# Moving LN2 among the next sequence's maxima, another order around QKV, two gate-up banks at the end: a fused adaLN attention and MoE kernel on one core

## The chip, the cores and the metric

One NeuronCore of a Trainium2 chip. The metric is the device time of one launch in microseconds (us).

## What is computed

For each of 16 sequences (512 tokens of 256 channels) an adaLN block, cut to what matters:

```python
mod = (silu(c) @ wmod) -> sa, ca, ga, sb, cb, gb      # ga, gb at least 0.25 in size
h = layernorm(x) * (1 + ca) + sa                      # LN1
q, k, v = h @ qkv_w.T + qkv_b                         # 16 heads of 16, rope on q and k
x = x + ga * (softmax(q k^T / 4) v @ proj_w.T + proj_b)
h = layernorm(x) * (1 + cb) + sb                      # LN2
y_e = silu(h @ w_gate[e]) * (h @ w_up[e]) @ w_down[e] # 16 experts, top 4 of 2 groups of 4
x = x + gb * (sum over 4 chosen experts of weight * y_e + shared expert, 256 wide)
```

## The kernel before

All work is in one program with an order written out by hand. It runs `ITERS` = 20 turns `b` of `POS` = 16 places `e` (L49, L106); every engine walks the same places, each with its own list of what it does in one (`iteration` at L642 POOL, L792 ACT, L1117 PE, L1529 DVE, L484 SP, the queue of most DMAs). The engines meet only at semaphores, and each works its list strictly in order.

**Attention of sequence b is in turn b.** Places 0 to 5 (`MAX_SLOTS`) compute row maxima of the scores. An item is two matmuls of 512 columns into two of the four score banks (`max_item`, L1004). Of 32 items DVE reduces 8 straight from the bank (`maximum`, L1252), and ACT copies 24 to bf16 (`copy_pair`, L744), which DVE folds four at a time one place later (`fold`, L1265, L1269). The banks go round in pairs, so an item waits for the reader of the item two before it. In place 6 (`QKV_SLOT`) PE computes q and k of the next sequence into all four score banks (`qk`, L855 to L857), and in place 7 (`V_SLOT`) v (`v_proj`, L1076 to L1078), into banks 0 and 1 once `rope(b + 1, 0)` has read q from them. DVE applies rope (six instructions for q, six for k, L1356, L1364, L1367) and adds v's bias (`v_bias`, L1373). Rope writes into `on`, two buffers that serve q and k in turn. ACT and POOL split them into three bf16 parts (`part_copies`, L773; `remainders`, L557), and rope of k waits until q's parts are done (`s_pp`). SP writes the parts out and reads them back stacked (`write_parts`, `stack`).

Places 8 to 12 hold the 16 groups of four exponentials (`EXP_GROUPS`): four score matmuls (L1028) into banks 0 to 2, four exponentials on ACT (L755), and one group later the product with v (`times_v`, L1040) into bank 3, called `O`. After every fourth group DVE divides (`norm`, L1299 to L1310). The next product may overwrite `O` only after the first instruction of `norm`, the transpose L1299. In its list DVE does `norm` "early" in a place when the place's first group starts a new quad of heads, and "late", behind the router's work, when a later one does. The router of sequence b-1 is in places 8 and 9 (`group_scores`, then `group_ranks` and `pick_experts`, L1433 to L1465), and LN1 of sequence b+2 in places 9 to 12.

Places 13 to 15 end the sequence (`TAIL` = 13): in 13 the last product, `norm` and the projection (L1088), evacuated by ACT (L778). In 14 PE turns it back (L1097), DVE adds the residual (L1382) and takes LN2's statistics (L1315 to L1320), and POOL computes rstd (L561). In 15 DVE normalises the rows (`ln_rows`, L1326), PE turns them (`turn_half`, L1047) into score banks 2 and 3, ACT evacuates them as `hf` (`h_evac`, L761), and POOL modulates the rows for the router's scatter (L568, L571). The next turn's second item waits for `h_evac`.

**The experts' steps lie between.** A step is 256 tokens: gate and up projections into the bank `GU` (`gate_up`, L883), tanh on ACT (L695), two products on DVE (`gated`, `times_up`, L1207, L1213), turned into bank `I` (`turn_inner`, L920), copied by ACT (`inner_out`, L718), `down` into bank `Y` (L937), and out of it (`result_out`, ACT L726 or DVE L1227) to DRAM. Places 4 to 7 hold the shared expert's four steps of sequence b-1, all others (from turn 3, place 3) the 192 routed steps: 24 for each of eight pairs of sequences. Before a routed `gate_up` PE reads two experts' addresses into registers (`value_load`, L877). The next step's tokens are turned one place ahead (`turn_tokens`, L904, bank `T`, only if the next place holds a routed step) and copied by ACT (L701) or DVE (L1219). In the order of PE in a place:

```python
gate_up(b, e); items or group; turn_tokens(next); down(previous); ...; turn_inner(b, e); rest
```

`gate_up` waits until both products of the step before have left `GU` (L870). Turns 16 to 19 hold only 39 routed and 4 shared steps, and the router of the last pair. From turn 17 on places 4 to 7 are empty.

POOL scatters a pair's rows by expert (32 indirect DMAs, L586), later gathers the results (32 more, L607, two to a group of 128x512) and weighs and adds them itself (L620 to L628), then adds each quarter to the output in DRAM (L632). For the last pair this comes after everything else (L682).

## Time and profile before

| | |
|---|---|
| median of 3 runs | 2784.41 us (2780.08 to 2790.0) |
| profiled execution | 2782.14 us, its span 2780.3 us |
| PE, DVE, ACT, POOL busy | 77%, 56%, 48%, 41% of the span |
| full turns 4 to 15 | 608.65 to 2451.45 us, 153.6 us each |
| turns 16 to 19 | 2451.45 to 2687 us |
| last gathers | 2686.95 to 2780.3 us |

"Busy" is the time in which an engine runs an instruction. In a timeline a line is one instruction or several of one kind ("x4"): start, duration, engine, line of the kernel, tiles written and read. In brackets stands the idle time of the engine before it and what ended that. "Issue" means that the engine waited for nothing that the profile shows. A turn's bounds are the starts of its first `gate_up`.

### The profile page before, as it was taken

How to read it: one execution, taken by the hardware profiler on the slowest of the kernel's cores; microseconds unless marked ns; L12 is line 12 of the kernel's file. 1: busy time of each engine (PE TensorE's matmuls, PEld its weight loads, DVE VectorE, ACT ScalarE, POOL GpSimd, SP SyncE). 2: the span in 40 equal slices, each digit the busy share in tenths (PEclk: the TensorE clock that was granted, in tenths of full speed). 3: DMA queues.
4: the chain of work that ended last, by engine and by line, in shares of the span. 5: the costliest groups of instructions: out<-in, count | busy, mean ns of one | idle time of the engine just before them, and what ended most of it. 6: DMA issues, size and time to landing. Idle time of an engine off the chain costs nothing.

```text
span 2780.3 us, 34141 instructions
## 1 busy us (share of the span) xinstructions
PE 2141.8 (77%) x10104; PEld 1171.7 (42%) x10104; DVE 1546.4 (56%) x3292; ACT 1331.2 (48%) x2335; POOL 1136.4 (41%) x996
## 2 busy tenths in 40 slices
PE   3678776888878888888878888888878888877740
PEld 2123132444444544444454545444544545455530
DVE  5636564646574665647565665646575655453320
ACT  0464554555555555555546555455555555521100
POOL 1010115100524734273515734373516634455847
PEclk7587787999999999999989999999999999989985
DMA  3554415151725445362626344362627244335532
GB/s 110 155 133 145 71 39 131 58 116 46 176 73 129 113 109 151 77 149 73 175 62 146 96 124 137 90 150 71 165 69 161 75 127 121 84 108 160 159 91 57
DMA packets 229405, 311.36 MB, mean 112 GB/s; under 512 B 28384, under 2 KB 205024, under 8 KB 222320
## 3 DMA queue, kind: packets, MB, share of 16 engines
q1 hardware_dynamic: 95856, 137.16, 20.8%
q10 hardware_dynamic: 100096, 96.49, 11.7%
q0 software_dynamic: 33280, 75.53, 11.0%
q8 instruction: 93, 1.52, 0.2%
q14 instruction: 80, 0.66, 0.1%
HBM read 170.08 MB, written 138.48 MB: 111 GB/s over the span
## 4 chain that ended last, share of the span: by engine, by line
PE 51%; DVE 17%; issue 12%; POOL 10%; ACT 6%; DMA 3%; SPq 0%; DVEq 0%; POOLq 0%; ACTq 0%
PE GU L883 16%; PE S L1004 7%; PE S L1028 7%; PE S L1040 6%; PE Y L937 5%; ACT pt L744 3%; DVE pt L1265 3%; DMA gat<-ys,idx 3%; POOL gat L607 3%; DVE mx L1252 2%; PE T L904 1%; POOL on L557 1%; PE S L1088 1%; PE I L920 1%; POOL acc L624 1%
## 5 line engine op out<-in xcount | busy, mean ns | idle before, releaser
L755 ACT ACTIVATE pt<-S 128x512 f32<-128x512 f32 x1024 | 548.0, 603 | 165.6 <-PE S L1028 157.5
L883 PE MATMUL GU<-w_s,hT 128*128 x1536 | 452.2, 446 | 137.7 <-issue 111.0
L1207 DVE SCALAR_TENSOR_TENSOR ff<-ff,GU 128x256 f32<-128x256 f32 x256 | 107.4, 420 | 669.6 <-ACT ff L695 668.3
L744 ACT ACTIVATE pt<-S 128x1024 bf16<-128x1024 f32 x384 | 385.1, 1028 | 96.4 <-PE S L1004 88.5
L883 PEld LDWEIGHTS GU<-w_s,hT 128*128 128x128 f32 x1536 | 321.9, 219 | 244.9 <-issue 198.8
L1004 PE MATMUL S<-ks,qs 96*128 96x512 bf16 x1024 | 342.4, 440 | 96.3 <-ACT pt L744 49.3
L557 POOL TENSOR_TENSOR on<-on,parts 128x512 f32<-128x512 f32 x64 | 73.6, 1162 | 757.1 <-ACT parts L773 757.1
L607 POOL DMA_INDIRECT gat<-ys,idx x256 | 260.1, 1016 | 276.7 <-DMA ys<-yst 181.6
L1028 PE MATMUL S<-qs,ks 98*128 98x512 bf16 x1024 | 331.9, 402 | 43.8 <-ACT pt L755 31.8
L695 ACT ACTIVATE ff<-GU 128x256 f32<-128x256 f32 x256 | 97.9, 383 | 474.6 <-PE GU L883 474.3
L1265 DVE TENSOR_TENSOR pt<-pt 128x2048 bf16<-128x2048 bf16 (+3 forms) x384 | 316.6, 825 | 9.9
L586 POOL DMA_INDIRECT hs<-rows,idx x256 | 251.5, 983 | 167.3 <-DVE idx L1504 84.2
L1040 PE MATMUL S<-pt,v_s 128*32 128x512 f32 x2048 | 282.0, 619 | 11.3 <-DVE nrm L1299 11.3
L937 PE MATMUL Y<-w_s,inT 128*128 (+1 forms) x1024 | 263.9, 386 | 1.7 <-ACT inT L718 1.7
L1028 PEld LDWEIGHTS S<-qs,ks 98*128 98x128 bf16 x1024 | 96.3, 99 | 362.8 <-ACT pt L755 296.1
L1004 PEld LDWEIGHTS S<-ks,qs 96*128 96x128 bf16 x1024 | 89.0, 105 | 281.4 <-ACT pt L744 146.5
L1252 DVE TENSOR_REDUCE mx<-S 128x2 f32<-128x1024 f32 x128 | 156.3, 1221 | 90.8 <-PE S L1004 90.6
L718 ACT ACTIVATE inT<-I 128x256 f32<-128x256 f32 x256 | 98.1, 383 | 226.9 <-PE I L920 226.5
L920 PE MATMUL I<-ident,ff 128*128 128x128 f32 x512 | 108.0, 293 | 126.2 <-DVE ff L1213 121.3
L937 PEld LDWEIGHTS Y<-w_s,inT 128*128 128x128 f32 x1024 | 183.6, 194 | 32.7 <-issue 14.2
L561 POOL TENSOR_TENSOR rstd<-ve,mhalf 128x4 f32<-128x4 f32 x32 | 33.3, 1041 | 359.2 <-DVE ve L1320 359.0
L773 ACT ACTIVATE parts<-on 128x512 bf16<-128x512 f32 x128 | 78.4, 627 | 163.0 <-DVE on L1367 134.6
(167 smaller groups left out, 2999.9 us busy)
## 6 DMA issues: line engine op xcount, KB each, us to landing
ys<-yst ACTq DMA_DIRECT2D x192, 256.0 KB, 2.5
hin<-hs ACTq DMA_DIRECT2D x176, 256.0 KB
part_rows<-parts SPq DMA_DIRECT2D x64, 384.0 KB, 2.6
qs<-part_rows SPq DMA_DIRECT2D x192, 128.0 KB
ks<-part_rows SPq DMA_DIRECT2D x192, 128.0 KB
hs<-yst SPq DMA_DIRECT2D x8, 1536.0 KB, 14.3
xl<-x SPq DMA_DIRECT2D x16, 512.0 KB, 4.6
xa<-x SPq DMA_DIRECT2D x16, 512.0 KB, 3.8
```

The lines of the kernel that those rows point to most:

```text
L586: pool.indirect_dma_start(hs[p % 2], at, rows[:, j // TOPK, :], None).then_inc(s_sc[j // (GATHERS // 2)], 16)
L607: pool.indirect_dma_start(gat[:, g % 2, t, :], None, ys[p % 2], at).then_inc(s_gt[g % 2], 16)
L744: act.activation(tiles_b[e % 2][:, 2 * j:2 * j + 2, :], S4[:, lo:lo + 2, :], ACT.Copy).then_inc(s_ra, 1)
L755: act.activation(pt[:, g % 2, j, :], S[s % 3], ACT.Exp, scale=SM_SCALE).then_inc(s_ex, 1)
L883: mm = pe.matmul(GU[:, t * C:(t + 1) * C], tokens[t][c], w_s[:, bass.ds(weights_at[n][t] + c * C, C)], start=(c == 0), stop=(c == CT - 1))
L920: mm = pe.transpose(I[:, t * P:(t + 1) * P], ff[n % 2][:, t, :], ident[:, :])
L937: mm = pe.matmul(Y[:, t * C:(t + 1) * C], inT[m % 2][:, t * P:(t + 1) * P], w_s[:, bass.ds(weights_at[m][t] + 2 * C, C)], start=(m == term ...
L1004: mm = pe.matmul(banks[j], qs[0:ROWS, h, q * P:(q + 1) * P], ks[0:ROWS, h, :], start=True, stop=True)
L1028: pe.matmul(S[s % 3], ks[0:ROWS + SHIFT_ROWS, h, kt * P:(kt + 1) * P], qs[0:ROWS + SHIFT_ROWS, h, :], start=True, stop=True).then_inc(s_st, 1)
L1040: mm = pe.matmul(O[32 * j:32 * j + 32, :], v_s[:, b % 2, kt, h * VW:h * VW + 32], pt[:, g % 2, j, :], start=(kt == 0), stop=(kt == TT - 1))
L1252: dve.tensor_reduce(mx[:, 2 * k:2 * k + 2], S4[:, lo:lo + 2, :], AX.X, ALU.max, negate=True).then_inc(s_rd, 1)
L1265: dve.tensor_tensor(tiles[:, :, 0:n], tiles[:, :, 0:n], tiles[:, :, n:2 * n], ALU.max).then_inc(s_fo, 1)
```

## The change

1. **LN2.** The projection and all behind it move on: `TAIL` is 14 (last product and `norm`), `PROJ` 15 (projection, its evacuation, turning back, residual). LN2 of sequence b is in turn b+1: statistics in place 0, rows in 1 (DVE), turned into bank `T` in places 2 and 3 (PE, then ACT), modulated at 4 (POOL). The second maxima item now waits only for the residual. In turn 16 it is places 0 to 2.
2. **Groups** of exponentials are 3, 3, 3, 3, 2, 2 in places 8 to 13. `ROWS_SLOT` goes to (5, 9), `STACK_SLOT` to (11, 14).
3. **QKV.** The last fold is cut in two: two steps ahead of `gated` in place 6, the rest behind rope of k in place 7. Rope of k is in place 7, behind `gated`. q's second part copies on ACT are in place 7, behind `tokens_out`. v's bias goes through the projection into its bias (8 small matmuls at the start), and ACT copies v out (2 instructions of 128x512).
4. **Tokens and results.** Below turn 16 ACT copies all tokens; DVE empties the bank of results in places 8 to 13.
5. **The end.** From turn 16 on gate-up alternates between `GU` and score bank 0, and the inner half of a step (`turn_inner`, `inner_out`, `down`) comes one place later. Empty shared places hold routed steps (`ITERS` = 19). Router and base slots of turn 16 move.
6. **Last gathers.** POOL only issues them, one tile each into the eight row buffers; DVE multiplies and adds in one instruction per tile.

```diff
-ROWS_SLOT = (4, 8)
+ROWS_SLOT = (5, 9)
-EXP_GROUPS = {8: 4, 9: 3, 10: 3, 11: 3, 12: 3}
+EXP_GROUPS = {8: 3, 9: 3, 10: 3, 11: 3, 12: 2, 13: 2}
-TAIL = 13
-STACK_SLOT = (10, 13)
+TAIL, PROJ = 14, 15
+STACK_SLOT = (11, 14)
-    return (4, 5, 8, 9, 10, 10, 11, 12) if b < NB else (0, 1, 1, 2, 3, 3, 3, 4)
+    return (4, 5, 8, 9, 10, 10, 11, 12) if b < NB else (3, 4, 4, 4, 5, 5, 6, 6)
+def second_norm(b):
+    return (1, 2, 3) if b < NB else (0, 1, 2)
+def base_slots(b):
+    return (6, 8) if b < NB else (7, 8)
+def inner_of(b, e):
+    be = (b, e) if b < NB else position_before(b, e)
+    return be if be in STEP and (be[0] >= NB) == (b >= NB) else None
+        gate_ups = (GU[:, :], S[0])
# POOL
+            def last_gather(j):
...
+                if j >= PT:
+                    pool.wait_ge(s_lw, j - PT + 1)
+                at = bass.IndirectOffsetOnAxis(ap=idx[:, (NPAIR - 1) % 3, j:j + 1], axis=0)
+                pool.indirect_dma_start(rows[:, j % PT, :], None, ys[(NPAIR - 1) % 2], at).then_inc(s_lgt[j % PT], 16)
-                        scatters = {4: range(GATHERS)}
+                        scatters = {6: range(GATHERS)}
+                    if 1 <= b <= NB and e == 0:
+                        rstd(b - 1, s_ln2, ve2, rstd2, s_rstd2)
+                    if 1 <= b <= NB and e == second_norm(b)[2] + 1:
+                        modulate(b - 1)
# ACT
+            def v_out(n):
+                for i in range(2):
+                    act.wait_ge(s_v, 2 * n + i + 1)
+                    act.activation(v_heads[n % 2][i][:, :, :, 0:HD],
+                                   S[i].rearrange("p (t h d) -> p t h d", t=2, h=H), ACT.Copy).then_inc(s_vb, 1)
+                    if e == PROJ and attends:
+                        proj_evac(b, 0)
+                        proj_evac(b, 1)
...
+                    if b >= NB and inner:
+                        inner_out(*inner)
                     if turned is not None:
-                        if not on_vector(b, e):
+                        if b < NB:
                             tokens_out(turned)
...
+                    if e == V_SLOT and more:
+                        part_copies(b + 1, 0, 1)
+                        v_out(b + 1)
+                    if b < NB and inner:
+                        inner_out(*inner)
...
+                    if 1 <= b <= NB and e in second_norm(b)[1:]:
+                        h_evac(b - 1, second_norm(b)[1:].index(e))
# PE
-                    pe.wait_ge(s_fd, 2 * n)
+                    pe.wait_ge(s_fd, 2 * n if b < NB else 2 * n - 2)
-                    pe.wait_ge(s_he2, 2 * b)
+                    pe.wait_ge(s_rs, 2 * b)
                     if step:
                         gate_up(b, e)
+                    if b >= NB and inner:
+                        turn_inner(*inner)
...
+                    if e == PROJ and attends:
+                        projection(b, 0)
+                        projection(b, 1)
...
+                    if 1 <= b <= NB and e in second_norm(b)[1:]:
+                        turn_h2(b - 1, second_norm(b)[1:].index(e))
# DVE
+                    if e == QKV_SLOT and attends:
+                        fold(b, last_fold, (0, 1))
                     if step:
                         gated(b, e)
                         times_up(b, e)
                     if e == QKV_SLOT and more:
                         rope(b + 1, 0)
+                    if e == V_SLOT and more:
+                        rope(b + 1, 1)
+                    if e == V_SLOT and attends:
+                        fold(b, last_fold, (2, 3, 4))
+                        split_maxima(b, 1)
+                    if 1 <= b <= NB and e == second_norm(b)[0] and e:
+                        second_rows(b - 1)
...
+                    if 1 <= b <= NB and e == 0:
+                        dve.wait_ge(s_rs, 2 * b)
+                        ln_stats(b - 1, xa, st2, mv2, ve2, s_ln2)
...
-                    if e == QKV_SLOT and more:
-                        rope(b + 1, 1)
-                    if e == V_SLOT and more:
-                        v_bias(b + 1)
+            def last_weigh(j):
...
+                dve.wait_ge(s_lgt[j % PT], 16 * (j // PT + 1))
...
+                dve.scalar_tensor_tensor(total, got, w, total, ALU.mult, ALU.add).then_inc(s_lw, 1)
```

## Rows read from the trace of the kernel before

**Rows 1.** Twelve turns: length, busy PE, PEld, DVE, ACT, POOL, clock, DMA

```profile
608.65:2451.45 1842.80, 1530.16 (x7472) 860.55 (x7473) 1106.22 (x2352) 1009.37 (x1781) 815.03 (x708) 0.93 0.44 113
```

**Rows 2.** Timeline of PE, end of turn 13 and start of turn 14

```profile
2139.70 1.98 PE L1088 MATMUL S<-on,pw_s 128*128 128x512 f32 x4 [1.69 <-DVE on L1310]
...
2155.44 1.97 PE L1047 MATMUL S<-ident,rows 128*128 128x128 f32 x8 [3.11 <-DVE rows L1326]
2157.20 3.62 PE L883 MATMUL GU<-w_s,hT 128*128 x8
```

**Rows 3.** Timeline of PE, one turn later, and end of turn 0

```profile
2308.92 1.09 PE L1047 MATMUL S<-ident,rows 128*128 128x128 f32 x8 [1.56 <-DVE rows L1326]
2310.65 3.24 PE L883 MATMUL GU<-w_s,hT 128*128 x8 [0.63 <-issue]
...
197.04 1.97 PE L1047 MATMUL S<-ident,rows 128*128 128x128 f32 x8 [5.57 <-DVE rows L1326]
```

**Rows 4.** Timeline of DVE: LN2's statistics, second maximum of place 0

```profile
2149.04 1.41 DVE L1315 BATCH_NORM_STATS2 st<-xa 128x6 f32<-128x256 f32 x4
...
2164.29 1.23 DVE L1252 TENSOR_REDUCE mx<-S 128x2 f32<-128x1024 f32 x1 [1.00 <-PE S L1004]
```

**Rows 5.** Groups by line: LN2's rows on DVE, its evacuation on ACT

```profile
L1326 DVE TENSOR_SCALAR rows<-xa,mv,rstd 128x256 f32<-128x256 f32 x64 | 24.0, 436 | 29.6 <-POOL rstd L561 29.6
...
L761 ACT ACTIVATE hf<-S,modB 128x512 f32<-128x512 f32 x32 | 23.1, 773 | 75.7 <-PE S L1047 75.7
```

**Rows 6.** Timeline of places 7 and 8 in turn 14

```profile
2221.72 0.60 ACT L701 ACTIVATE hT<-T 128x512 f32<-128x512 f32 x1 [2.93 <-PE T L904]
...
2217.70 3.71 POOL L557 TENSOR_TENSOR parts<-on,parts 128x512 bf16<-128x512 f32 x2
...
2228.58 0.69 PE L920 MATMUL I<-ident,ff 128*128 128x128 f32 x2 [6.89 <-DVE ff L1213]
2230.07 3.78 PE L883 MATMUL GU<-w_s,hT 128*128 x8 [0.80 <-issue]
```

**Rows 7.** Timeline of place 9, turn 14: router (first, last), PE

```profile
2253.06 0.22 DVE L1433 TENSOR_TENSOR tmp<-tmp 128x64 f32<-128x64 f32 x1
...
2257.18 0.22 DVE L1465 SCALAR_TENSOR_TENSOR comb<-tmp,rc 128x64 f32<-128x64 f32 x1
...
2250.80 1.03 PE L937 MATMUL Y<-w_s,inT 128*128 x4
...
2252.41 1.06 PE L1040 MATMUL S<-pt,v_s 128*32 128x512 f32 x8
```

**Rows 8.** Timeline of PE, place 10 of turn 13

```profile
2108.06 0.65 PE L1047 MATMUL T<-ident,xl 128*128 128x128 f32 x4 [2.03 <-DVE xl L1326]
...
2110.32 1.93 PE L1040 MATMUL S<-pt,v_s 128*32 128x512 f32 x8 [0.95 <-DVE nrm L1299]
```

**Rows 9.** Timeline of PE and ACT: steps of turn 17

```profile
2591.87 1.99 PE L883 MATMUL GU<-w_s,hT 128*128 x8 [1.62 <-issue]
...
2593.89 0.38 ACT L695 ACTIVATE ff<-GU 128x256 f32<-128x256 f32 x1 [3.23 <-PE GU L883]
...
2595.24 0.44 PE L920 MATMUL I<-ident,ff 128*128 128x128 f32 x2
...
2596.73 1.99 PE L883 MATMUL GU<-w_s,hT 128*128 x8 [1.05 <-DVE hT L1219]
...
2558.29 1.99 PE L883 MATMUL GU<-w_s,hT 128*128 x8 [1.09 <-DVE hT L1219]
...
2565.26 1.99 PE L883 MATMUL GU<-w_s,hT 128*128 x8 [1.03 <-DVE hT L1219]
```

**Rows 10.** Timeline of POOL: first two of the last gathers, last store

```profile
2686.95 1.09 POOL L607 DMA_INDIRECT gat<-ys,idx  x1 [35.91 <-DMA ys<-yst]
2688.33 0.98 POOL L607 DMA_INDIRECT gat<-ys,idx  x1 [0.30 <-issue]
...
2771.69 1.34 POOL L632 DMA_DIRECT2D out<-acc  x1 [0.54 <-POOL acc L628]
```

More of the change, by code:

```diff
@@ L78 @@
 SHARED_POS = range(4, 8)
-ROUTED_POS = [e for e in range(POS) if e not in SHARED_POS]
-BASE_SLOT = (6, 8)
 FIRST_STEP = (3, 3)
@@ L92, in router_slots, with schedule @@
 def router_slots(b):
[L95 to L107 removed]
+    return (4, 5, 8, 9, 10, 10, 11, 12) if b < NB else (3, 4, 4, 4, 5, 5, 6, 6)
[3 more added lines that the diff above has]
+    return (6, 8) if b < NB else (7, 8)
+def schedule():
+    steps, routed = {}, 0
+    for b in range(ITERS):
+        for e in range(POS):
+            if e in SHARED_POS and b <= NB:
+                if b:
+                    steps[b, e] = ("shared", 4 * (b - 1) + SHARED_POS.index(e))
+            elif (b, e) >= FIRST_STEP and routed < PAIR_STEPS * NPAIR:
+                steps[b, e] = ("routed", routed)
+                routed += 1
+    assert routed == PAIR_STEPS * NPAIR
+    return steps
+ITERS = NB + 3
+STEPS = schedule()
+def step_at(b, e):
+    return STEPS.get((b, e))
+ORDER = list(STEPS)
 STEP = {be: n for n, be in enumerate(ORDER)}
@@ L349, in build @@
         s_fin = [sem(f"s_fin{i}") for i in range(2)]
+        s_lgt = [sem(f"s_lgt{i}") for i in range(PT)]
+        s_lw, s_lq = sem("s_lw"), sem("s_lq")
         def later(b):
@@ L681, in _ @@
                 iteration(b)
-            gathers(NPAIR - 1, range(GROUPS_G + 1))
+            for quarter in range(4):
+                for j in range(QUARTER_OPS * quarter, QUARTER_OPS * (quarter + 1)):
+                    last_gather(j)
+                if quarter:
+                    last_out(quarter - 1)
+            last_out(3)
         @block.scalar
@@ L846, in _ @@
                 part_copies(0, t, 1)
+            v_out(0)
             for b in range(ITERS):
@@ L886, in gate_up @@
                 mm.then_inc(s_gu, 1)
-            turned = {"tokens": 0, "halves": CT, "logits": 0}
+            turned = {"tokens": 0, "halves": CT, "logits": 0, "second": 0}
             def turn_bank_free():
@@ L1180, in _ @@
                               c_silu[:, c * NB:(c + 1) * NB], start=(c == 0), stop=(c == CT - 1))
+            pe.wait_ge(s_const, 16 * CONST_DMAS)
+            for k in range(CT):
+                for c in range(CT):
+                    pe.matmul(S[3][:, k:k + 1], pw_s[:, c, k * P:(k + 1) * P], vb_s[:, c:c + 1],
+                              start=(c == 0), stop=(c == CT - 1))
             for bank, lo, hi in ((GU, 3 * C, 5 * C), (Y, 5 * C, 6 * C)):
@@ L1253, in maximum, with fold @@
                                   negate=True).then_inc(s_rd, 1)
-            def fold(b, e):
+            def fold(b, e, steps=range(FOLD_STEPS)):
                 k = steps_of_folds * b + FOLD_STEPS * e
                 tiles = tiles_b[e % 2]
-                dve.wait_ge(s_ra, ring_act * b + FOLDED * (e + 1))
-                n = N
-                for step in range(FOLD_STEPS - 1):
-                    n //= 2
+                if 0 in steps:
+                    dve.wait_ge(s_ra, ring_act * b + FOLDED * (e + 1))
+                for step in steps:
+                    n = N >> min(step + 1, FOLD_STEPS - 1)
+                    if step == FOLD_STEPS - 1:
+                        break
                     if step:
@@ L1266, in fold @@
                                       ALU.max).then_inc(s_fo, 1)
+                if FOLD_STEPS - 1 not in steps:
+                    return
                 dve.wait_ge(s_fo, k + FOLD_STEPS - 1)
@@ L1651, in _ @@
                                        ALU.add))
+            step(dve.tensor_tensor(pb_s[:, :], pb_s[:, :], S[3][:, 0:CT], ALU.add))
             g = tab[:, :, GA:GA + 2]
```

165 lines of the change are left out of this document (85 added, 80 removed).

## Prediction

> **What bounds the kernel now.** I read the timeline by engine first, cut at the starts of the gate-ups, then the busy time by stretch, then the chain of waits. Twelve of the sixteen turns take 1842.80 us; in them PE is busy for 1530.16 us, DVE for 1106, ACT for 1009, POOL for 815, and PE's granted clock is 0.93 [rows 1]. PE's work is what a turn is long for, and a change pays if it takes waits or low clock from PE. The reader should see four kinds of them. At the end of a turn PE waits for the projection's input (1.69 us) and for LN2's rows (3.11 us), and then runs at the lower of its two levels: the gate-up takes 3.62 us where it takes 1.99 us elsewhere [rows 2]. After an even turn the wait is 1.56 us and the gate-up 3.24 us; in turn 0, with no routed steps between, the wait is 5.57 us [rows 3]. At the end of place 7 PE waits 6.89 us for `gated`, which stands behind rope of k on DVE, and the next gate-up takes 3.78 us [rows 6]. In place 10 it waits 2.03 and 0.95 us [rows 8]. In the late turns a step takes 4.86 us (2591.87 to 2596.73), of which gate-up is 1.99 [rows 9]. The last 93.35 us (2686.95 to 2780.3) are POOL's alone [rows 10].
>
> **The change, part by part.** The sum is made against the profiled execution, 2782.14 us, that is its span of 2780.3 and 1.8 around it; it lies 2.3 us below the median of the runs, 0.1%, so no correction. There are 13 turns with routed steps (3 to 15), 3 without, and the late ones.
>
> *End of a turn.* The projection is a place later than its `norm`, so the 1.69 goes; LN2 no longer stands before the maxima, so the 3.11 goes; with them the low clock, 3.62 - 1.99 = 1.6 for the gate-up and 1.97 - 1.09 = 0.9 for the turning [rows 2, 3]. That is 7.3 after an odd turn. After an even one 1.56 + 1.25 = 2.8 [rows 3]. Mean 5.0. Against it: in place 0 the statistics (1.41, and five short instructions, some 0.5) come between the two maxima that DVE reduces itself, and there DVE had only 1.00 idle [rows 4], so the last item is 1.0 late. Gain 4.0. The evacuation of the projection now stands ahead of tokens and results on ACT in place 15; it is ready in PE's shadow, so nothing.
>
> *LN2 in places 1 to 3.* The rows (4 x 0.436 = 1.7 on DVE, in place 1 ahead of the maximum) and two evacuations (0.77 each on ACT, ahead of two copies) [rows 5]. All on the path would be 3.3, all in idle time 0. DVE has idle time before `gated` in these places, ACT while a gate-up runs; I take 0.9. POOL's rstd is now behind the last eight scatters or a group of gathers; they end, by the pace of 1.3 us each, before the statistics do. The modulation moves to place 4, needed only by the scatter in place 11, so nothing.
>
> *QKV.* `gated` no longer waits for rope, so the 6.89 goes. Late next is the third score bank, which rope of k must have read. Its chain: ACT takes the tokens at 2221.72 and is free at 2222.3, copies q's second part (0.65), POOL makes its remainder in 3.71 / 2 = 1.85 [rows 6], until 2224.9, and rope of k (2.1 per half) ends at 2229.1. Without the move the third score matmul came at about 2234.5 (gate-up from 2230.07, 3.6 us to the first, two more at half speed). Gain 5.4, less 1.0 because PE stops for 4 us after two score matmuls and then runs at the lower level for a while: 4.4. v's copies (two of 0.6) are on ACT behind those of q, done at 2224.7, ahead of need; v's bias leaves DVE. The first two fold steps ahead of `gated` in place 6 cost nothing as long as PE is in its 5.8 us of q and k.
>
> *Groups.* With three groups in place 8 the first product of heads 4 to 7 falls to the third group of place 9, and its `norm` is now "late", behind 4.35 us of router (2253.06 to 2257.4). From the start of `down` in place 9 (2250.80), DVE needs 1.2 to its result, 0.9 for that and the maxima's copy, 4.35 for the router, 0.7 for the transpose: 7.1. PE needs 0.9 for `down`, 0.2 for turning the maxima, 1.9 for a group (scores 0.9, product 1.0), 0.2 and 0.65: 3.8 [rows 7]. **A new wait of 3.3 us**, with about 2.0 of low clock behind it, as after the 3.11 [rows 2]. Bounds: 0 if DVE is early, 7 if all of it is unhidden. I take 5.3. In place 10 `norm` is no longer needed within the place, and the tokens' copy (0.7) has left DVE, so most of 2.03 + 0.95 and its low clock go after odd turns (3.0) and the 0.95 after even ones [rows 8]: 2.0. Copying tokens on ACT falls into the gap between its two first groups, where it waits for PE; nothing.
>
> Per turn: 4.0 - 0.9 + 4.4 - 5.3 + 2.0 = 4.2, times 13 is **55**.
>
> *Turns 0 to 2.* The end of a turn gives 5.57 and the slow turning, some 8 [rows 3], of which LN2's 3.5 us on DVE between maxima, where PE is not the bound, come back: 4.5. QKV gives its 4.4. The router's wait isn't there, as DVE has no results to take out. 9 x 3 = **27**.
>
> *Late steps.* The step before empty places took 7.0 (2558.29 to 2565.26) against 4.86 [rows 9]; there are two such, 4. Two banks let the gate-up start without `times_up`, but in the new order `down` needs `inner_out`, which stands on ACT behind the tanh of the same place: tanh at 2.02 after the gate-up's start [rows 9], copy until 2.83, `down` released at 2.97. The next gate-up comes some 1.5 after the last release in front of it (2595.24 to 2596.73 [rows 9]), time for the two register reads and their dispatch. With four matmuls between I take 4.6 for a step, so 0.25 x 39 = 10. Bounds: 0, and 1.5 x 39 = 58 if PE's work (3.4) alone counted. The router of turn 16 and its LN2: 4, bounds -5 and 10. Together **18**.
>
> *Last gathers.* 32 issues of 0.98 + 0.30 [rows 10] are 41.0, three stores between them 1.64 each, 4.9; then landing, DVE's multiply-add, the gate and the store some 5.5, and as before 7.3 from the last store's issue to the end (2773.03 to 2780.3). 58.7 for 93.35: **35**. DVE needs about 0.5 per tile and keeps up. If a gather took twice its issue in the queue, 0 would be left.
>
> Sum: 55 + 27 + 18 + 35 = 135, so **2647 us**.
>
> **The rivals.** *DVE comes in time for the late `norm`*, or the wait hides another one: 13 x 5.3 = 69 more, 2578 us. For it: DVE is only 60% busy in a turn [rows 1]. Against it: the order is strict, and nothing else stands between. Chance 0.20.
>
> *The clock stays up.* A granted 0.93 is 14% of the time at 1.2 GHz, so 7% or 10.7 us of a turn lost [rows 1]; my sum takes 1.9 of it back and adds 3. If the low stretches came only from the waits that go, and the new ones were too short, 13 x 11.8 = 153 more: 2494 us. Against it: PE still stops 4 us in place 8, and low stretches are also found between maxima. Chance 0.07. The Trainium skill (TensorE: Matmul & The Clock Gate, "What's actually happening") has the throttled level as the default, which activity releases; by that rule each wait removed gives back more than itself. The trace agrees for the two waits of rows 2 and 6.
>
> *The loop gives nothing.* The maxima places are held by ACT and DVE, so LN2 costs its 3.3 there and the second maximum its 1.0, and QKV's gain ends in the same bank: 13 x 4.2 and half of the 27 are lost, 2715 us. Chance 0.15.
>
> *Slower.* POOL is in order, and LN2's rstd is now in place 0. If it came a block of eight scatters late (10 us), DVE would stand in place 1 with `gated`'s successors, maxima and folds behind it, and PE behind the banks. The other terms (80 us) are eaten from 6.2 us net per turn on, that is 10.4 beyond my sum: 2790 us. Against it: after the change the scatters no longer wait for rstd and end earlier. Chance 0.04.
>
> *It doesn't do what it says:* the waits return elsewhere in all stretches, within 0.3% of before (what a measurement of this kernel can tell from no change). Chance 0.02.
>
> **How the numbers follow.** The forecast, with its own range of 2600 to 2695, has 0.52. The range of 2560 to 2722 takes in the first rival and the third, each with some of its own spread left out (0.87 less 0.07). Faster by over 0.3%: 0.94; within: 0.02; slower: 0.04.
>
> **What would show it.** Right: no wait of PE for `gated` in place 7, one of about 4 us for a score bank in place 8; a wait of about 3 us for the transpose L1299 before a product in place 9, with the router in front of that on DVE; maxima right after the first gate-up of a turn; late steps of 4.6 us; 59 us from the first last gather to the end. Wrong: an average turn under 146 or over 153 us, a PE wait for rope longer than before, or POOL's rstd ending DVE's idle time in place 1.

## The result and the profile after

The changed kernel takes 2635.43 us (median of 4 runs, 2634.26 to 2637.43) beside 2782.51 us for the kernel before on the same chip: ratio 0.9468, 95% interval 0.9448 to 0.9488. The forecast was 2647. The profiled run took 2634.74 us, its span 2632.9, the mean granted clock 0.907 (before 0.889).

First the busy time of the same twelve turns, 4 to 15 (columns as in [rows 1]):

```profile
564.50:2355.61 1791.11, 1526.76 (x7462) 864.30 (x7473) 1085.13 (x2261) 1040.29 (x1850) 815.94 (x709) 0.93 0.44 117
```

PE does the same work at the same 0.93, in 51.7 us less: what went is waiting. Turn 4 starts 44.1 us earlier (608.65 to 564.50). From turn 16 to the start of the last step there are 211.5 us for 226.4, and from the first last gather to the end 55.3 for 93.35. With 1.3 us lost between these two stretches, 44.1 + 51.7 + 14.8 + 38.0 - 1.3 = 147.3, the difference of the spans (147.4).

Then the timelines that answer to the rows of before. PE at the end of turn 13 [rows 2]:

```profile
2053.87 3.60 PE L1172 MATMUL S<-on,pw_s 128*128 128x512 f32 x8
...
2059.86 1.99 PE L958 MATMUL GU<-w_s,hT 128*128 x8
2061.68 1.03 PE L1081 MATMUL S<-ks,qs 96*128 96x512 bf16 x4
```

Neither of the two waits is left, the gate-up takes 1.99 us, and maxima follow it at once. Places 7 and 8 of turn 14, PE [rows 6]:

```profile
2132.42 0.38 PE L997 MATMUL I<-ident,ff 128*128 128x128 f32 x2
2133.35 1.99 PE L958 MATMUL GU<-w_s,hT 128*128 x8 [0.56 <-ACT hT L767]
2135.43 0.59 PE L1105 MATMUL S<-qs,ks 98*128 98x512 bf16 x2
2139.37 0.61 PE L1105 MATMUL S<-qs,ks 98*128 98x512 bf16 x2 [3.35 <-DVE on L1460]
```

`gated` no longer holds PE; the third score bank does, 3.35 us, until rope of k has read it (L1460). Place 9, the end of the router on DVE, the late `norm` and PE [rows 7]:

```profile
2159.82 0.23 DVE L1551 SCALAR_TENSOR_TENSOR comb<-tmp,rc 128x64 f32<-128x64 f32 x1
2160.08 0.72 DVE L1392 STREAM_TRANSPOSE nrm<-S 128x512 f32<-128x512 f32 x1
...
2160.85 1.66 PE L1117 MATMUL S<-pt,v_s 128*32 128x512 f32 x8 [2.62 <-DVE nrm L1392]
2162.44 0.61 PE L1105 MATMUL S<-qs,ks 98*128 98x512 bf16 x1
2162.84 2.76 PE L958 MATMUL GU<-w_s,hT 128*128 x8
```

The new wait stands where it was looked for, 2.62 us, with 0.6 + 0.8 of low clock behind it (1.66 for 1.06, 2.76 for 1.99). Two late steps [rows 9], and the first and last of the last gathers with the last store [rows 10]:

```profile
2562.69 1.99 PE L958 MATMUL GU<-w_s,hT 128*128 x8 [0.56 <-DVE hT L1308]
...
2565.51 1.13 PE L1014 MATMUL Y<-w_s,inT 128*128 x4 [0.18 <-ACT inT L784]
2567.15 1.99 PE L958 MATMUL S<-w_s,hT 128*128 x8 [0.51 <-DVE hT L1308]
...
2577.60 1.08 POOL L693 DMA_INDIRECT rows<-ys,idx  x1 [22.07 <-DMA ys<-yst]
...
2619.84 0.95 POOL L693 DMA_INDIRECT rows<-ys,idx  x1 [0.30 <-issue]
...
2624.19 1.25 POOL L699 DMA_DIRECT2D out<-acc  x1 [2.03 <-DVE acc L1631]
```

Late steps take 4.46 and 4.51 us in turn (median of the 26 in turns 17 and 18: 4.51, before the change 4.91). The most useful reading cuts PE's timeline at the starts of the gate-ups. Mean length of each place over turns 4 to 14, in us (e2, e4, e5, e6, e8 and e10 are runs below):

```
place    0    1    2    3    4    5    6    7    8    9   10   11   12   13   14   15   turn
before 10.0  8.4  8.8  6.4  8.4  7.0  9.3 13.6 15.0 11.4 12.5 10.6 10.4  9.5  4.9  8.6  154.7
after   9.3  9.9  8.4  6.5  8.6  9.3 11.2  6.0 15.4 14.2 11.8 10.7  7.8  7.9  5.1  7.8  150.0
e1      9.2  9.8  8.5  6.4  8.8  9.6 11.5  6.0 15.3 12.6 12.7 10.5  7.9  7.8  5.0  7.8  149.4
e2      9.3 11.1  8.4  6.5  8.4  7.5 10.1  6.0 18.6 14.3 11.3 10.7  7.9  7.9  5.1  7.9  150.9
e4      9.3 10.1  8.8  6.5  8.8  9.0 10.8  6.0 17.2 12.9 12.6  8.1  7.8  7.8  5.1  7.8  148.9
e5      9.8  9.8  8.7  6.4  8.4  7.7 10.5  6.0 16.2 14.3 11.7 10.5  7.9  7.9  5.1  7.8  148.7
e6      9.1  9.8  8.5  6.5  8.6  9.0 11.1  6.0 15.1 14.0 12.0 12.7 10.5  5.0  4.9  8.0  150.7
e8      9.7 10.4  9.0  6.4  8.6  9.3 10.8 14.3 12.5 13.6 12.6 10.7  7.9  7.9  5.1  7.8  156.5
e10     9.2  9.4  8.8  6.5  8.4  7.6 10.4  6.0 17.9 12.8 13.4  8.2  7.9  7.8  5.1  7.9  147.4
```

The reader should see three things that the total hides: places 5 and 6 grew by 4.2 us, which no step of the forecast has; place 9 grew by 2.8; and places 12 to 15 are shorter though they hold one group of exponentials more.

The same mean clock hides as much. The granted clock of each place, between the same starts, gives PE's time at the lower of its two levels (at a mean of 0.80 it is 40% of the place), again in us per turn:

```
place    0    1    2    3    4    5    6    7    8    9   10   11   12   13   14   15   turn
before  4.0  1.5  2.5  1.2   -    -    -   4.5  5.1   -   1.4  0.1   -    -    -   1.6   22.0
after   0.7  4.0  1.2  0.3   -   2.7  3.9   -   3.7  2.1  1.3   -    -    -    -    -    19.9
e2      0.9  5.2  1.7  0.3   -   0.5  1.7   -   6.8  2.5  0.9   -    -    -    -    -    20.5
```

The low clock didn't go, it moved: out of places 0, 7 and 15, whose waits went, and into places 1, 5, 6 and 9. For places 5 and 6 of turn 14, before and after (columns as in [rows 1], the clock third from the end):

```profile
2200.19:2216.47 16.28, 14.85 (x69) 9.29 (x68) 13.24 (x22) 8.30 (x12) 1.15 (x1) 1.00 0.09 24
2104.99:2127.35 22.36, 19.09 (x71) 11.49 (x71) 18.02 (x26) 8.20 (x12) 7.68 (x6) 0.77 0.13 20
```

How far can such a table be trusted? e3, e7, e9 and e11 (below) leave the loop as it is in the kernel after, and their turns take 149.4, 149.7, 150.6 and 149.9 us; e12 has the loop of e10 and takes 148.1 for 147.4. Most of that lies in place 1 (9.2 to 10.7 us, of which 2.9 to 5.0 at the lower level) and place 10 (11.5 to 12.4); the other places agree within 0.6. So a difference of under 1 us in a turn, or in places 1 and 10, tells nothing by itself.

### The profile page after: what moved, and what is told of

Same layout as the page of the kernel before. It is cut to its first block and busy times, and to the rows that moved or that the text cites. A ratio compares the mean times of both kernels' runs of the same rounds, so it can differ in the third digit from the quotient of the medians.

```text
span 2632.9 us, 34209 instructions
## 1 busy us (share of the span) xinstructions
PE 2116.5 (80%) x10096; PEld 1172.9 (45%) x10112; DVE 1535.5 (58%) x3213; ACT 1364.2 (52%) x2419; POOL 1096.0 (42%) x964
## 3 DMA queue, kind: packets, MB, share of 16 engines
q10 hardware_dynamic: 100096, 96.49, 12.5%
## 5 line engine op out<-in xcount | busy, mean ns | idle before, releaser
L958 PE MATMUL GU<-w_s,hT 128*128 x1376 | 374.4, 419 | 103.6 <-issue 86.9
L1081 PE MATMUL S<-ks,qs 96*128 96x512 bf16 x1024 | 332.4, 434 | 146.7 <-DVE mx L1341 59.5
L1295 DVE SCALAR_TENSOR_TENSOR ff<-ff,GU 128x256 f32<-128x256 f32 x234 | 98.1, 419 | 455.7 <-ACT ff L760 455.1
L1356 DVE TENSOR_TENSOR pt<-pt 128x2048 bf16<-128x2048 bf16 (+3 forms) x384 | 351.4, 915 | 9.3
L958 PEld LDWEIGHTS GU<-w_s,hT 128*128 128x128 f32 x1376 | 270.6, 206 | 192.0 <-issue 156.6
L1117 PE MATMUL S<-pt,v_s 128*32 128x512 f32 x2048 | 287.0, 629 | 37.6 <-DVE nrm L1392 37.6
L760 ACT ACTIVATE ff<-GU 128x256 f32<-128x256 f32 x234 | 89.6, 383 | 393.7 <-PE GU L958 393.7
L1014 PE MATMUL Y<-w_s,inT 128*128 (+1 forms) x1024 | 280.5, 404 | 10.5 <-ACT inT L784 10.4
L649 POOL DMA_INDIRECT gat<-ys,idx x224 | 228.2, 1019 | 87.7 <-issue 71.3
L958 PE MATMUL GU<-w_s,hf 128*128 128x256 f32 x496 | 140.4, 434 | 5.7 <-ACT hf L826 5.7
L610 POOL TENSOR_TENSOR rows<-rows,both 128x1024 f32<-128x1024 f32 x16 | 46.1, 2880 | 226.6 <-PE T L1124 226.5
```

The lines of the kernel that those rows point to most:

```text
L649: pool.indirect_dma_start(gat[:, g % 2, t, :], None, ys[p % 2], at).then_inc(s_gt[g % 2], 16)
L958: mm = pe.matmul(gate_ups[gate_up_bank(n)][:, t * C:(t + 1) * C], tokens[t][c], w_s[:, bass.ds(weights_at[n][t] + c * C, C)], start=(c == ...
L1014: mm = pe.matmul(Y[:, t * C:(t + 1) * C], inT[m % 2][:, t * P:(t + 1) * P], w_s[:, bass.ds(weights_at[m][t] + 2 * C, C)], start=(m == term ...
L1081: mm = pe.matmul(banks[j], qs[0:ROWS, h, q * P:(q + 1) * P], ks[0:ROWS, h, :], start=True, stop=True)
L1117: mm = pe.matmul(O[32 * j:32 * j + 32, :], v_s[:, b % 2, kt, h * VW:h * VW + 32], pt[:, g % 2, j, :], start=(kt == 0), stop=(kt == TT - 1))
L1295: dve.scalar_tensor_tensor(ff[n % 2][:, :, :], ff[n % 2][:, :, :], 1.0, gu[gate_up_bank(n)][:, :, 0, :], ALU.add, ALU.mult).then_inc(s_fd, 1)
```

## Experiments

All are the kernel after with one edit, unless said otherwise. Kernels of this family differ from run to run by up to 1% (e4: 2613 to 2640), so a difference of under 10 us between medians is read from places, not from the total.

**e1, the late `norm` ahead of the router in place 9.**

```diff
+                    if e == 9:
+                        for quad in late:
+                            norm(b, quad)
                     if 1 <= b <= NB and e == router_b:
                         group_ranks(b - 1)
...
-                    for quad in late:
+                    for quad in late if e != 9 else ():
                         norm(b, quad)
```

> Kernel after, with the late norm of place 9 moved ahead of the router's ranks on DVE. Theory (the new wait in place 9 is the router's 4.1 us in front of that norm): PE's waits for nrm before a product, 37.6 us over 15, go to under 10, and with the lower clock behind each (product 1.66 for 1.06, gate-up 2.76 for 1.99) a turn gets 3 to 4 us shorter: 2635 - 13 x 3.5 = 2590 us, 2580 to 2605. Rival (PE's wait only changes its place, as the step's own gated and the tokens of place 10 now stand behind the router): 2625 us or more, and place 10 longer by what place 9 gains.

2624.68 us (2616.41 to 2628.89). The waits for `nrm` before a product are gone, and place 9 is 1.6 us shorter, but place 10 is 0.9 longer. The same place of turn 14 on PE:

```profile
2159.90 1.07 PE L1117 MATMUL S<-pt,v_s 128*32 128x512 f32 x8
2160.90 0.39 PE L1105 MATMUL S<-qs,ks 98*128 98x512 bf16 x1
2163.15 3.50 PE L958 MATMUL GU<-w_s,hT 128*128 x8 [1.86 <-issue]
```

The product starts at once, and then PE stops 1.86 us before the next gate-up, which runs at the lower level. The rival has most of it: of an expected 3 to 4 us per turn 0.6 is left, which is no more than turns of one and the same loop differ by. What fills the stop is in the rows of PE's sequencer (the part that takes PE's instructions in order, with waits and register reads among them). It must read two experts' addresses from `te` into registers before the gate-up. Here are these reads (shortest, median, longest in ns, first and last start) with the stretch that they fill, in e1, and below them the reads in the kernel after, with the 2.8 us ahead of them (in the stretches the DMA engines' busy share is second from the end):

```profile
L952 PEldq TENSOR_LOAD <-te x2: 909/912/915, 2160.5 to 2161.8; - x2
2160.51:2162.71 2.20, 0.78 (x9) 0.10 (x1) 1.92 (x17) 1.41 (x3) 0.00 (x0) 1.00 1.02 345
...
L952 PEldq TENSOR_LOAD <-te x2: 296/296/297, 2161.0 to 2161.7; - x2
2158.20:2161.00 2.80, 0.18 (x5) 0.15 (x8) 2.53 (x13) 1.39 (x3) 0.00 (x0) 1.00 1.02 343
```

In e1 the reads fall into the write of the parts (two DMAs of 384 KB, issued from 2158.80 on), which fills the DMA engines, and take 0.91 us each. In the kernel after that write is nearly over when the wait for `nrm` ends (busy share 0.20 from 2161.00 to 2162.00), and they take 0.30. It is so in every turn: ahead of place 10 a read takes 0.30 us on average in the kernel after, 0.90 in e1, 0.86 in e4 and 0.84 in e10, and before the change 0.36. No run moved the write or the reads apart.

**e2, LN2's modulation on POOL in place 8 instead of 4.**

```diff
-                    if 1 <= b <= NB and e == second_norm(b)[2] + 1:
+                    if 1 <= b <= NB and e == (8 if b < NB else second_norm(b)[2] + 1):
                         modulate(b - 1)
```

> Kernel after, with LN2's modulation on POOL moved from place 4 to place 8 (ahead of the remainders of v's half), away from the folds of places 4 to 6. Theory (DVE's folds and POOL's modulation hold each other up: four folds took 6.79 and 5.34 us beside it, and places 5 and 6 of the turn became 1.4 and 2.6 us longer than before the change): the folds' 351 us come down to under 310, places 5 and 6 of a turn without gathers there go back to about 7 and 9.3 us, and the kernel takes 2595 to 2615 us. Rival (the folds are late because LN2 stands in places 1 to 3 on DVE and ACT, not because of POOL): under 8 us of gain, and the folds' sum above 340 us.

2646.37 us, slower by 11, and yet half of the theory is shown. In the kernel after, DVE's folds and POOL's modulation in place 4 of turn 14:

```profile
2094.27 6.79 DVE L1356 TENSOR_TENSOR pt<-pt 128x2048 bf16<-128x2048 bf16 x4
...
2103.80 5.34 DVE L1356 TENSOR_TENSOR pt<-pt 128x2048 bf16<-128x2048 bf16 x4
...
2095.13 2.57 POOL L610 TENSOR_TENSOR rows<-rows,both 128x1024 f32<-128x1024 f32 x1 [1.81 <-PE T L1124]
2097.78 2.67 POOL L613 TENSOR_TENSOR rows<-rows,both 128x1024 f32<-128x1024 f32 x1
...
2110.77 1.03 PE L1081 MATMUL S<-ks,qs 96*128 96x512 bf16 x2 [2.81 <-ACT pt L810]
...
2115.96 3.62 PE L958 MATMUL GU<-w_s,hf 128*128 128x256 f32 x8
```

Undisturbed, four folds take 2.73 us (one such row starts at 2114.99). Here they take 6.79; the next four start late and meet POOL's gathers, ACT's copies stand behind them, PE waits 2.81 us, and its next gate-up runs at the lower level (3.62 us). With the modulation away the 384 folds take 285.1 us instead of 351.4 (316.6 before the change), and places 4 to 6 take 26.0 instead of 29.1. The loss is in place 8, where POOL's multiply (2147.73 to 2150.08 in e2) now stands beside rope of k:

```profile
2148.20 2.43 DVE L1460 TENSOR_TENSOR on<-on,nrm 128x512 f32<-128x512 f32 x1
...
2153.44 1.03 PE L1105 MATMUL S<-qs,ks 98*128 98x512 bf16 x2 [5.79 <-DVE on L1460]
```

An addition of 0.69 us takes 2.43, until 0.55 us after the end of POOL's multiply, and PE waits 5.79 us instead of 3.35.

**e3, turn 16's gathers 14 to 16 behind its scatters.**

```diff
-                        gathered = {0: [11], 1: [12], 2: [13], 5: [14, 15, 16]}
+                        gathered = {0: [11], 1: [12], 2: [13], 7: [14, 15, 16]}
```

> Kernel after, with the three gather groups of turn 16's place 5 moved behind the scatters (place 7), where they stood in the kernel before. Theory (the router of that turn is on the path of PE, and its short instructions are held up by POOL's multiplies and adds: 1.50, 1.32, 1.80, 0.99, 1.02 and 1.17 us for 0.17 to 0.23): place 5 of turn 16 goes from 14.5 to about 8 us, and the kernel takes 2628 us. Rival (that place is long because the rank's matmuls stand in it and wait for the whole router, whatever POOL does): 13 us or more in that place and within 2 us of 2635.

Place 5 of turn 16 goes from 14.5 to 8.0 us, turn 16 from 92.9 to 86.2; the median of 2633.26 us (2622.78 to 2638.53) is too rough for 6.5 us. In the kernel after (DVE's router, POOL beside it, PE behind both):

```profile
2386.60 1.50 DVE L1495 TENSOR_SCALAR rv<-rv 128x64 f32<-128x64 f32 x1 [0.73 <-ACT rv L860]
2388.14 1.32 DVE L1496 TENSOR_TENSOR rv<-rv,gb_s 128x64 f32<-128x64 f32 x1
...
2386.98 1.06 POOL L664 TENSOR_TENSOR gat<-gat,wk 128x512 f32<-128x512 f32 x1
2388.12 1.26 POOL L666 TENSOR_TENSOR acc<-acc,gat 128x512 f32<-128x512 f32 x1
...
2399.20 0.36 PE L1037 MATMUL I<-sel,ones_t 128*128 128x16 bf16 x8 [11.59 <-issue]
```

Each of DVE's two instructions ends within 0.1 us of POOL's beside it (2388.10 and 2388.04, 2389.46 and 2389.38). In e3 they take 0.20 and 0.22, and PE waits 5.06 us for 11.59.

**e4, four groups in place 8.**

```diff
-EXP_GROUPS = {8: 3, 9: 3, 10: 3, 11: 3, 12: 2, 13: 2}
+EXP_GROUPS = {8: 4, 9: 3, 10: 3, 11: 2, 12: 2, 13: 2}
```

> Kernel after, with four groups of exponentials in place 8 as before the change, and two in place 11 for it. Theory of the forecast (three groups in place 8 cost 5.3 us in place 9, and save 2.0 in place 10): PE's long wait for nrm in place 9 goes, those before the product in place 10 come back, and a turn is 2 to 4 us shorter: 2585 to 2610 us. Rival (the split of the groups is of no matter, as the router's work on DVE meets another norm or the copy of tokens): within 8 us of 2635.

2634.57 us (2612.94 to 2639.88), a median no better than the kernel after's where 2585 to 2610 were expected. PE's waits for `nrm` fall from 37.6 to 14.2 us over 15 turns, and places 8 to 11 from 52.1 to 50.9: 1.2 us per turn where 2 to 4 were expected. Neither theory holds in full. It also prices a group: place 11 takes 10.7 us with three and 8.1 with two, 2.6 each, while the fourth group in place 8 costs 1.8 (15.4 to 17.2). And place 9 stays 1.5 us longer than before the change (12.9 for 11.4) though its `norm` is early again: the long reads of e1 stand there too.

**e5, the modulation between the remainders of q and of k.**

```diff
-                    if 1 <= b <= NB and e == second_norm(b)[2] + 1:
+                    if b == NB and e == second_norm(b)[2] + 1:
                         modulate(b - 1)
...
                         remainders(b + 1, 0, 0)
+                    if 1 <= b < NB and e == QKV_SLOT:
+                        modulate(b - 1)
+                    if more and e == QKV_SLOT:
                         remainders(b + 1, 0, 1)
```

> Kernel after, with LN2's modulation on POOL between the remainders of q and those of k, in the 5 us in which POOL and DVE both wait (place 7). Theory (the gain of places 4 to 6 in the run that put it into place 8 was real, 29.1 to 26.0 us, and was lost in place 8, 15.4 to 18.6, only because it held up rope of k): places 4 to 6 take about 26 us, place 8 15 to 16, a turn 2.5 us less, the kernel 2600 to 2612 us. Rival (what POOL takes there comes out of the chain to rope of k all the same): place 8 over 17 us, kernel 2625 to 2645.

2630.95 us (2621.74 to 2636.33). Places 4 to 6 take 26.6 us, place 8 16.2, a turn 148.7: half of the expected gain from turn 4 on. The rival is right for the first turns, which are shorter, so the modulation is in rope's way: PE waits 6.86 us for a score bank there, and turn 4 starts 16 us later (580.47).

**e6, the groups in five places again.**

```diff
-EXP_GROUPS = {8: 3, 9: 3, 10: 3, 11: 3, 12: 2, 13: 2}
+EXP_GROUPS = {8: 3, 9: 3, 10: 3, 11: 4, 12: 3}
```

> Kernel after, with the sixteen groups of exponentials in five places again (3, 3, 3, 4, 3, and none in place 13). Theory (a group adds 2.65 us to a place, and a routed step without one takes 4.9 us against 2.55 beside groups, so each place that the groups are spread over hides 2.3 us; this is the part of the end of the turn that the forecast left out): place 11 and 12 become 2.6 us longer each, place 13 3 us shorter, a turn 2.3 us longer, the kernel 2660 to 2675 us. Rival (the end of the turn gained by its waits alone): within 8 us of 2635.

2649.46 us (2643.86 to 2661.7), 14 us more in the median where 25 or more were expected. Place 11 is 1.9 longer, 12 2.6 longer, 13 2.9 shorter: the theory's pattern, 1.7 us per turn for its 2.3. A whole turn is only 0.7 longer, so the size isn't shown to better than 1 us.

**e7, one gate-up bank in the late turns.**

```diff
-    return (n - first + 1) % 2 if n >= first else 0
+    return 0
...
-                    pe.wait_ge(s_fd, 2 * n if b < NB else 2 * n - 2)
+                    pe.wait_ge(s_fd, 2 * n)
```

> Kernel after, with one gate-up bank in the late turns instead of two (the order of the step as in the change). Theory (the second bank is what makes a late step 4.5 us instead of 4.9, because the gate-up need not wait for the multiply by up): a late step takes 4.9 us or more, 42 steps give 16 to 25 us, the kernel 2650 to 2662 us. Rival (the new order of the copies alone shortens the step): 4.5 to 4.6 us per step, kernel within 6 us of 2635.

2646.65 us (2640.18 to 2652.37). A late step takes 4.76 us (gate-ups at 2505.13 and 2509.89), turn 16 96.4 us for 92.9. The theory expected 4.9 or more and the rival 4.6 or less; each has a part. Of the step's way from 4.9 by way of 4.76 to 4.46 or 4.51, the bank is about 0.3 and the new order 0.1.

**e8, rope of k ahead of `gated` in place 7.**

```diff
+                    if e == V_SLOT and more:
+                        rope(b + 1, 1)
                     if step:
                         gated(b, e)
                         times_up(b, e)
...
-                    if e == V_SLOT and more:
-                        rope(b + 1, 1)
```

> Kernel after, with rope of k ahead of the gating of place 7 on DVE, as its sequence was before the change. Theory of the forecast (the gating behind rope cost PE its 6.9 us wait, and the new order changes it for a wait of 3 to 4 us for a score bank): PE waits 6 us or more for gated at the end of place 7, that for rope in place 8 goes, a turn is 4 to 6 us longer, the kernel 2690 to 2715 us. Rival (rope of k ends at the same time in both orders, so PE only waits one place earlier): within 15 us of 2635.

2715.07 us (2709.63 to 2717.69), a turn 6.5 us longer. The theory holds: place 7 takes 14.3 us, place 8 12.5, and in PE's waits (us in total, times, longest) stands

```profile
PE I L997 <- DVE ff L1301: 101.9, 16, 7.6
```

With this one order taken back, a turn of 156.5 us is longer than before the change (154.7).

**e9, the last 32 tiles gathered and weighed by POOL alone.**

```diff
-            for quarter in range(4):
...
-            last_out(3)
+            gathers(NPAIR - 1, range(GROUPS_G + 1))
...
-            for j in range(GATHERS):
-                last_weigh(j)
```

> Kernel after, with the last 32 tiles gathered and weighed by POOL alone, as before the change. Theory (POOL's own multiplies and adds, not the gathers, filled the last 93 us of the kernel before): the stretch from the first last gather to the end is 93 us again instead of 55.3, the kernel 2673 us, 2666 to 2680. Rival (with the late steps quicker, the first of these gathers starts no earlier, or the DMA queue sets the pace): under 25 us more.

2673.96 us (2658.34 to 2682.47); from the first last gather to the end 93.4 us (2587.32 to 2680.7). As expected, 38 us.

**e10, three edits together:** e3, e4, and e5 from turn 4 on only.

```diff
-                    if 1 <= b <= NB and e == second_norm(b)[2] + 1:
+                    if (1 <= b < 4 or b == NB) and e == second_norm(b)[2] + 1:
                         modulate(b - 1)
...
+                    if 4 <= b < NB and e == QKV_SLOT:
+                        modulate(b - 1)
```

> Kernel after, with three of the changes tried so far: turn 16's gathers behind its scatters (6.5 us in its profile), the modulation between the remainders from turn 4 on only (1.3 us per turn, without the 16 us that it cost in the first turns), and four groups of exponentials in place 8 (1.1 us per turn). Theory (they act in different places, so they add): 2635 - 6.5 - 12 x 1.3 - 12 x 1.1 = 2600 us, 2590 to 2612. Rival (they meet in place 8, where rope of k and the fourth group both stand): 2620 us or more.

**2596.99 us** (2590.96 to 2600.31, 6 runs), ratio to before 0.9339 [0.9314, 0.9364]: faster than both kernels. A turn takes 147.4 us, turn 16 86.1, and the edits add up, as the theory had it (2600 expected).

**e11, the tokens' copy on ACT in the late turns.**

```diff
-                        if b < NB:
-                            tokens_out(turned)
+                        tokens_out(turned)
...
-                    if b >= NB and turned is not None:
-                        tokens_out(turned)
```

> Kernel after, with the copy of the turned tokens on ACT in the late turns too. Theory (a late step is a chain of gate-up 2.0, tanh, the two gatings, the copy of the tokens behind them on DVE, and PE's 0.5 until the next gate-up; on ACT, behind the copy of the inner rows, that copy ends 0.5 us earlier): a late step takes 4.0 to 4.2 us instead of 4.5, 40 steps give 12 to 20 us, the kernel 2615 to 2624 us. Rival (the chain of tanh, gating, turning, copy and down is what a step takes, and only the end of the wait changes): 4.4 us or more, within 5 us of 2635.

2630.54 us (2621.61 to 2631.64), and the step is still 4.46:

```profile
2503.29 1.99 PE L957 MATMUL GU<-w_s,hT 128*128 x8 [0.69 <-issue]
...
2506.11 1.13 PE L1013 MATMUL Y<-w_s,inT 128*128 x4 [0.18 <-ACT inT L784]
2507.75 1.99 PE L957 MATMUL S<-w_s,hT 128*128 x8 [0.51 <-issue]
```

The theory falls. `hT` is no longer what ends the wait, and the gate-up comes no sooner: it follows the start of `down` by 1.64 us as before. What the edit does shorten is turn 16, by 4.1 us (88.8 for 92.9, in its places 0 to 2 and 7), about the 5 us between the medians.

**e12, e10 and the copy of the inner rows ahead of the tanh.**

```diff
+                    if b >= NB and inner:
+                        inner_out(*inner)
                     if step:
                         gate_tanh(b, e)
...
-                    if b >= NB and inner:
-                        inner_out(*inner)
```

> The three changes together (2597 us), and in the late turns the copy of the inner rows ahead of the tanh of the same place on ACT. Theory (a late step is the way from its gate-up's start to the release of down, 2.97 us of it, and the 1.5 us that PE's sequencer takes from its last release to the next gate-up; the copy is the last release, so what it moves ahead the step gets shorter): the copy is 0.3 to 0.4 us earlier, a late step 4.1 to 4.2 us, 42 steps give 12 to 17 us, the kernel 2580 to 2586 us. Rival (the tanh behind the copy moves gating and turning by as much, and the step is the longer chain over two steps): a late step 4.45 us or more, the kernel within 5 us of 2597.

2598.53 us (2592.81 to 2603.34), the step 4.55:

```profile
2456.52 1.13 PE L1017 MATMUL Y<-w_s,inT 128*128 x4
2458.31 1.99 PE L961 MATMUL S<-w_s,hT 128*128 x8 [0.66 <-DVE hT L1311]
```

`down` has lost its wait, but starts 2.76 us after the gate-up where it was 2.82: PE is only then done with its own two turnings, so 0.06 is all that an earlier copy can give. The copy itself starts only 0.07 us earlier (2.24 us after the gate-up for 2.31), and the tanh is now 0.5 later (2.52 for 2.03), so are `gated`, `times_up` and the tokens' copy behind it, and the gate-up waits for `hT`. No gain, as the rival had it, and partly for its reason; but moving the copy can't help in any case, as a late step is bound by PE's own sequence, 2.76 us to `down` and 1.64 from there to the next gate-up, with two chains over other engines just under it. Most of the 1.64 is the two register reads again (0.30 us each, and 0.35 to 0.45 behind each until the next instruction). e11's edit and e12's at once weren't tried; by these rows they would give 0.06 us per step (an estimate), and e11's on top of e10 perhaps its 4 us in turn 16.

## Why the prediction was right, and where it wasn't

The forecast of 2647 us lies 12 us above the result. Its terms, beside what the table and the runs give, in us per turn (less is a gain):

```
term                                          forecast   measured  from
end of a turn (12 to 15 and 0, as e6)           -4.0      -5.9     43.4 to 37.5
groups over six places instead of five           -        -1.7     e6 to after, 11 to 13
LN2 in places 1 to 3                            +0.9      +1.2     23.6 to 24.8
places 4 to 6                                    0        +4.4     24.7 to 29.1
QKV (7 and 8, one group of 2.6 put back)        -4.4      -4.6     28.6 to 24.0
late norm, place 9                              +5.3      +2.8     11.4 to 14.2
place 10                                        -2.0      -0.7     12.5 to 11.8
sum                                             -4.2      -4.5     turn: 154.7 to 150.0
```

The 0.2 between -4.5 and the turn's -4.7 is rounding and the difference between two runs. (The place starts are those of the gate-ups in the timeline.) The terms of places 1 to 3 and of place 10 are no larger than what runs of one and the same loop differ by.

**The sum per turn came out by errors that cancel.** Two steps of it failed.

*Missed: places 4 to 6.* The forecast moved the modulation to place 4, "needed only by the scatter in place 11, so nothing". It asked who waits for the result, and not what else runs beside it. Beside it run the folds, and they and POOL's instruction hold each other up, PE's waits in these places grow by 1.6 us (2.2 to 3.8), and PE then spends 6.5 us at the lower level where it spent none. e2 gives 3.1 of the 4.4 us back; what it leaves is 0.4 us of waits and 2.2 us at the lower level. What causes this rest no run shows.

*Missed: the sixth place of groups.* A place with three groups takes 10.7 us and one with two 8.1, so a place costs some 2.9 beside its groups; one without groups takes 5.0 (place 13 of e6). Each more place that the groups are spread over hides up to 2.1; e6 shows 1.7 in three places and 0.7 in the turn.

*End of a turn.* The mechanism was right (the waits of 1.69 and 3.11 and the low clock are gone), the size short by 1.9. The transposes of LN2's rows themselves, 1.09 to 1.97 us in place 15 [rows 2, 3], leave it too, and the forecast counted only their low clock. The low clock was larger too: 5.6 us per turn at the lower level in places 15 and 0, which go to 0.7, where the forecast's 1.9 us of loss would be 3.8. This is read from the two traces alone; no run puts the projection and LN2 back by themselves.

*QKV.* Right in mechanism, and in size as near as it can be read: the wait of 6.89 goes, one of 3.35 (forecast about 4) comes in place 8, and e8 shows that a turn is 6.5 us longer without the new order. With the fourth group put back at what it costs in place 8 itself (1.8, e4) instead of 2.6, the gain is 5.4.

*Place 9.* The wait was there with its cause, at 2.62 us for 3.3 and 1.4 of low clock for 2.0. And yet the place grew by 2.8 only, and of that 1.5 stays in e4, without the late `norm`. The forecast lacked what the wait covers: with the `norm` early, the register reads ahead of the next gate-up run into the write of the parts, take three times as long and stop PE for 1.86 us (e1). The change itself brought them together: after the start of place 9 in turn 14 the write is issued 4.3 us before the change and 8.3 us after it. So e1 can't win the wait back as it stands; whether it could with the write moved wasn't tried. Place 10 then gave 0.7 where 2.0 was forecast.

*Turns 0 to 3* gained 44.1 us where 27 + 4.2 were forecast. Up to place 7 of turn 1 9.5 us went, from there to place 7 of turn 2 15.4, and the rest behind that; which wait gave how much wasn't separated. And it would have been more: the mechanism of the slower rival is there, once. In turn 3 LN2's rstd stands on POOL behind the scatters of turn 2, which run on back to back (one each 1.26 us) until 436.41 (DVE's rows, PE's maxima):

```profile
437.58 1.38 DVE L1419 TENSOR_SCALAR rows<-xa,mv,rstd 128x256 f32<-128x256 f32 x4 [14.03 <-POOL rstd L603]
...
440.15 1.89 PE L1081 MATMUL S<-ks,qs 96*128 96x512 bf16 x4 [12.59 <-DVE mx L1341]
```

That the scatters end before the statistics do, as the forecast assumed, fails here, and this is one of its own signs of being wrong, POOL's rstd ending DVE's idle time in place 1. In the turns 4 to 15, 150 us long, it never does. Its other sign is there as well, a PE wait for rope longer than before (3.35 us in place 8 for 1.3 at most), but that is the very wait which the forecast put at about 4 us.

*Late steps.* 4.46 and 4.51 us for 4.6, by the chain that the forecast named (`down` released behind tanh and inner copy, and the next gate-up 1.64 us after `down`'s start), with PE's own sequence 0.06 us behind it (e12). Two banks are 0.3 of it (e7). The term for turn 16's router and LN2, "4, bounds -5 and 10", came out at the other end: places 0 to 7 of turn 16, which hold them, take 55.7 us for 50.9, because place 5 takes 14.5, of which e3 takes back 6.5. The late steps, with the empty places, gave 19.6 for 14: here too two errors cancel, and the whole stretch gave 14.8 for 18.

*Last gathers.* 55.3 us for 58.7, a gain of 38.0 for 35; e9 gives them back.

*The rivals.* The clock didn't stay up: 0.93 in the twelve turns in both kernels, and 19.9 us of a turn are still at the lower level, for 22.0. The forecast had taken 1.9 us of loss from it and added 3; the traces have more on either side, as the second table shows, and nothing of its places 5 and 6. The Trainium skill (TensorE: Matmul & The Clock Gate, "What's actually happening") has activity as what releases the clock; by that rule the new stops keep it down, and the traces agree (gate-ups of 3.62 and 2.76 us at places 6 and 10 of turn 14, each behind a wait). That DVE would be in time for the late `norm` fell with [2.62 <-DVE nrm]; that the loop gives nothing, with 4.3 us per turn.

## To carry to other kernels

When an instruction of POOL is moved, list what DVE does in its new place: two engines that never wait for each other's data can still stop each other. Before removing a wait, ask which stop lies right behind it in time; in place 9 two register reads beside full DMA engines stood there, 1.86 us, in the late step PE's own sequence 0.06 us behind. In the twelve turns of the kernel after, PE's stops before a gate-up that no engine ends add up to 81 us, more than any wait for another engine, and in the rows looked at they are these reads. And a sum that fits is not a working that fits: cut both traces at the same points and compare term by term, and ask of the clock where it is low, not only how low it is on average.

## What the runs showed of the hardware

DVE and POOL exclude each other in whole instructions: 0.20 and 0.22 us (e3) became 1.50 and 1.32 beside POOL's 1.06 and 1.26, 0.69 became 2.43 beside 2.35, four folds 6.79 for 2.73, and the modulation's multiply 2.88 us on average where it was 2.35. Reductions didn't stretch: the folds' last step, a reduce, took 0.42 us in all six rows of turn 14, one of them (2109.18) beside a multiply of POOL's (2109.14 to 2110.40). The Trainium skill (SBUF — State Buffer, "Who interferes with whom") states that VectorE and GpSimd share one pair of ports, that a VectorE instruction with two SBUF inputs or in a two-port mode is held against a GpSimd instruction, and that the loser is blocked for the whole instruction; the traces agree, by the ends 0.1 us apart in the rows of the kernel after under e3. By that rule a reduce of one input isn't held, which the 0.42 bears out.

A read from `te` into a register of PE's sequencer isn't of one length. In e1 the 96 reads during which these were under 20% busy took 0.29 to 0.34 us, and the 179 during which they were over 95% busy 0.29 to 1.10, 0.47 on average. So full DMA engines go with long reads, but don't make every one long; which transfer holds a read up isn't shown.
